# Seven block products for the query projection of a pair of heads

### What is the reference?

```python
h_q = (x @ w_q.T).reshape(b, lq, H, DH)
h_k = (key_value_states @ w_k.T).reshape(b, lk, H, DH)
h_v = (key_value_states @ w_v.T).reshape(b, lk, H, DH)
score = jnp.einsum('bqhd,bkhd->bhqk', h_q, h_k)
score = score + position_bias[None]
score = jax.nn.softmax(jnp.where(m, score, -jnp.inf), axis=-1)
score = jnp.where(m, score, 0.0)
attn = jnp.einsum('bhqk,bkhd->bqhd', score, h_v).reshape(b, lq, H * DH)
out = attn @ w_out.T
```

### What was edited?

From pair 2 on, the query projection of both heads by both halves of the queries, a 2 by 2 block product with the width in two halves, is done as seven products of blocks (Strassen's algorithm in Winograd's form). Four sums of blocks of the normalised input (`s_hi`, `s_lo`) are made once, in pairs 0 and 1, on VectorE and ScalarE. Four sums of weight blocks are made for each pair on GpSimd (`weight_sums`); one of them overwrites its block in place, the other three get their own high and low parts, 768 columns. Seven sums of products for each pair are done on VectorE (`query_sums`), in PSUM banks 0 and 4 and three buffers of 512. ScalarE copies two products instead of four. Units 0, 1 and 2 do two, three and two products, unit 3 none; there the transposes of the probabilities follow the key projection (late pairs) or three fills (early pairs). In all pairs but the first, the attended output is now split before the exponentials on ScalarE, and before the normalisation on VectorE. Key weights of pairs 1 to 5 are no longer loaded, and key weights are split in two halves. The cut below goes through the engines in this order: GpSimd, ScalarE, VectorE (from `query_sums`), TensorE (from `term`).

```diff
+        PRODUCTS = ("11", "22", "5", "6", "3", "7", "4")
...
+            def weight_sums(i):
+                w11, w21, w22, w12 = (block(WQ)[:, n * 256:(n + 1) * 256] for n in range(4))
+                t3, t2, t4 = (w_sum[:, n * 256:(n + 1) * 256] for n in range(3))
+                t1 = w12
+                pool.wait_ge(ld_w[WQ], i * 16 + 16)
+                pool.tensor_tensor(t3, w22, w12, ALU.subtract).then_inc(w_sum_s, 1)
...
+                pool.tensor_tensor(t1, w12, w11, ALU.subtract).then_inc(w_sum_s, 1)
...
+                pool.tensor_tensor(t2, w22, t1, ALU.subtract).then_inc(w_sum_s, 1)
...
+                pool.tensor_tensor(t4, w21, t2, ALU.subtract).then_inc(w_sum_s, 1)
...
-                    if u == 0:
-                        weight_lo(QK1, i)
-                weight_lo(WO, i)
+                    if u == 0 and keys:
+                        k_lo(i, 1)
+                    if u == 0 and not plain:
+                        q_sum_lo(i)
+                    if u == 1 and more and not then_plain:
...
+                        weight_sums(i + 1)
+                o_lo(i)
                 if more:
-                    weight_lo(QK0, i + 1)
-                    weight_lo(WV, i + 1)
+                    q_main_lo(i + 1)
+                    if then_keys:
+                        k_lo(i + 1, 0)
+                    v_lo(i + 1)
...
                 for u in range(4):
...
-                    act.wait_ge(q_done, i * 4 + (u + 1))
-                    copy(q, PS[0]).then_inc(q_s, 1)
+                    if plain:
+                        act.wait_ge(q_done, i * 4 + (u + 1))
+                        copy(q_buf[0], PS[0]).then_inc(q_s, 1)
+                    elif u == 0:
+                        act.wait_ge(q_done, q_count(i, 1))
+                        copy(q_buf[1], PS[0]).then_inc(q_s, 1)
+                    elif u == 1:
+                        act.wait_ge(q_done, q_count(i, 3))
+                        copy(q_buf[2], PS[4]).then_inc(q_s, 1)
                     if u > 0 or not first:
                         transposed(i, u)
                     if u == 0:
-                        weight_hi(QK1, i)
+                        if not early:
+                            k_high(i, 1)
+                        if not plain:
+                            q_sum_high(i)
                     elif u == 2:
-                        weight_hi(WO, i)
+                        o_high(i)
                     elif u == 3 and not last:
-                        weight_hi(QK0, i + 1)
+                        q_main_high(i + 1, then_plain)
                     if not early:
                         act.wait_ge(k_done, k_count(i) + (u + 1))
                         copy(k_own, PS[1].rearrange("p (a b) -> p a b", a=HB)).then_inc(k_s, 1)
+                    if u == 3 and then_keys:
+                        k_high(i + 1, 0)
...
+                    if not first:
+                        attended(i, u)
                     act.wait_ge(nmx_s, i * 4 + (u + 1))
...
-                    if not first:
-                        attended(i, u)
...
+                def query_sums(u):
+                    def add(n, o, a, b):
+                        dve.tensor_tensor(o, a, b, ALU.add).then_inc(q_sum_s, 1)
+                        return n
+
+                    qc, qu, qd = q_buf
+                    if u == 0:
+                        dve.wait_ge(q_done, q_count(i, 2))
+                        dve.wait_ge(q_s, q_copies(i, 1))
+                        add(1, qc, PS[4], qu)
+                    elif u == 1:
+                        dve.wait_ge(q_done, q_count(i, 4))
...
+                        add(2, qu, PS[0], qu)
+                        dve.wait_ge(q_s, q_copies(i, 2))
...
+                        add(3, qc, qu, qd)
+                        dve.wait_ge(q_done, q_count(i, 5))
...
+                        add(4, qc, PS[4], qc)
+                    else:
+                        dve.wait_ge(q_done, q_count(i, 6))
+                        add(5, qu, PS[0], qu)
+                        dve.wait_ge(q_done, q_count(i, 7))
...
+                        add(6, qc, PS[4], qu)
+                        add(7, qd, qd, qu)
+
                 for u in range(4):
+                    if not plain and u < 3:
+                        query_sums(u)
...
+                def term(ps, w, at, xh, xl):
+                    for c in range(2):
+                        col = slice(at * 256 + c * P, at * 256 + (c + 1) * P)
+                        last = split_mm(ps, w[0][:, col], w[1][:, col], xh[:, c, :], xl[:, c, :], c == 0, c == 1)
+                    last.then_inc(q_done, 1)
+
+                def query_0():
+                    pe.wait_ge(w_ready[Q_MAIN], i + 1)
+                    term(PS[0], qm, 0, xT_hi[:, 0:2, 0:HALF], xT_lo[:, 0:2, 0:HALF])
+                    pe.wait_ge(at_lo_s, i * 4 - 1)
+                    term(PS[4], qm, 1, xT_hi[:, 2:4, 0:HALF], xT_lo[:, 2:4, 0:HALF])
+
+                def query_1():
+                    pe.wait_ge(at_lo_s, i * 4)
+                    term(PS[4], qm, 3, s_hi[0], s_lo[0])
+                    pe.wait_ge(w_ready[Q_SUM], i - PLAIN + 1)
+                    term(PS[0], qt, 1, s_hi[1], s_lo[1])
+                    pe.wait_ge(q_s, q_copies(i, 2))
+                    term(PS[4], qm, 2, s_hi[3], s_lo[3])
+
+                def query_2():
+                    pe.wait_ge(q_sum_s, q_sums(i, 2))
+                    term(PS[0], qt, 0, s_hi[2], s_lo[2])
+                    pe.wait_ge(at_lo_s, i * 4 + 1)
+                    term(PS[4], qt, 2, xT_hi[:, 2:4, HALF:T], xT_lo[:, 2:4, HALF:T])
...
                 def scores(u):
-                    pe.wait_ge(q_s, i * 4 + (u + 1))
+                    if plain:
+                        pe.wait_ge(q_s, i * 4 + (u + 1))
+                    else:
+                        pe.wait_ge(q_sum_s, q_sums(i, (1, 4, 6, 7)[u]))
...
-                    project(u, 0)
-                    if u > 0 or not first:
-                        transpose_p(i, u)
+                    if plain:
+                        query(u)
+                    elif u == 0:
+                        query_0()
+                    elif u == 1:
+                        query_1()
+                    elif u == 2:
+                        query_2()
+                    if plain or u < 3:
+                        if u > 0 or not first:
+                            transpose_p(i, u)
...
                     if not early:
-                        project(u, 1)
+                        key(u)
+                    if not plain and u == 3 and not early:
+                        transpose_p(i, u)
...
-                    start, cut_at = (4, 6) if first and u == 0 else (0, 3)
+                    start, cut_at = (4, 6) if first and u == 0 else (0, 4 if early and not plain and u == 3 else 3)
                     for eighth in range(start, cut_at):
                         row_fills(u, eighth)
+                        if early and not plain and u == 3 and eighth == 2:
+                            transpose_p(i, u)
                     scores(u)
```

More of the change, by code:

```diff
@@ L48 @@
 TAKEN = -1.0e38
-QK0, QK1, WV, WO = range(4)
+WQ, WK, WV, WO = range(4)
+Q_MAIN, Q_SUM, K_0, K_1, V_ALL, O_ALL = range(6)
 BLK = 1024
@@ L62 @@
 EARLY = 5
+PLAIN = 2
 EARLY_TILES = 4 * EARLY
@@ L149, in gated_layers @@
         at_hi, at_lo = cut(R, 4096, 2, T), cut(R, 6144, 2, T)
-        w_hi = [R[:, 8192:9216], R[:, 12288:13312], R[:, 10240:11264], R[:, 14336:15360]]
-        w_lo = [R[:, 9216:10240], R[:, 13312:14336], R[:, 11264:12288], R[:, 15360:16384]]
+        qm_hi, qm_lo = R[:, 8192:9216], R[:, 9216:10240]
+        qt_hi, qt_lo = XN_R[:, 2048:2816], XN_R[:, 2816:3584]
+        w_hi = {WK: R[:, 12288:13312], WV: R[:, 10240:11264], WO: R[:, 14336:15360]}
+        w_lo = {WK: R[:, 13312:14336], WV: R[:, 11264:12288], WO: R[:, 15360:16384]}
+        w_sum = RAW2[:, 3328:4096]
+        s_hi = [cut(R, 0, 2, HALF), cut(R, 2048, 2, HALF), kw[:, 0], cut(XN_R, 0, 2, HALF)]
+        s_lo = [cut(R, 1024, 2, HALF), cut(R, 3072, 2, HALF), kw[:, 1], cut(XN_R, 1024, 2, HALF)]
+        s_raw = [XN[:, 4:6, :], XN[:, 6:8, :]]
+        S_FROM = (0, 1, 1, 0)
+        q_buf = [kraw[:, 0, :], kst[:, 2, :], XN[:, 7, :]]
         k_own = cut(F, 2048, HB, P)
-        q = kraw[:, 0, :]
         pT = kraw[:, 1, :].rearrange("p (b q) -> p b q", b=HB)
@@ L257, in gated_layers @@
         mask_ready = sem("mask_ready")
-        w_hi_s = [sem(f"w_hi{i}") for i in range(4)]
-        w_ready = [sem(f"w_ready{i}") for i in range(4)]
-        q_done, q_s = sem("q_done"), sem("q_s")
+        w_hi_s = [sem(f"w_hi{i}") for i in range(6)]
+        w_ready = [sem(f"w_ready{i}") for i in range(6)]
+        w_sum_s = sem("w_sum_s")
+        s_in, s_hi_s, s_ready = sem("s_in"), sem("s_hi_s"), sem("s_ready")
+        q_done, q_s, q_sum_s = sem("q_done"), sem("q_s"), sem("q_sum_s")
         k_done, k_s = sem("k_done"), sem("k_s")
@@ L306, in early_bank, with k_pairs, q_count, q_copies @@
```

(225 more changed lines are left out.)

22 lines of the change are left out of this document (12 added, 10 removed).

### Where does the old version spend its time?

One profiled execution on the slowest core, in us unless ns is written; L12 is line 12 of the kernel. 1 busy time (PEld: TensorE's weight loads), 2 busy tenths in 40 slices (PEclk: granted clock), 3 DMA queues, 4 the chain that ended last, 5 costly groups with the idle time before them and its releaser, 6 DMA issues.

```text
span 1142.6 us, 18108 instructions
## 1 busy us (share of the span) xinstructions
PE 1128.0 (99%) x6430; PEld 980.0 (86%) x6430; DVE 512.2 (45%) x1490; ACT 446.4 (39%) x1081; POOL 315.9 (28%) x191
## 2 busy tenths in 40 slices
PE   8999999999999999999999999999999998999998
PEld 7788888989989888888888888888888886888886
DVE  5745753343343333332223233223333346777675
ACT  4452254444444434343434343433344345222221
POOL 4250233243244132322323131313231320222121
PEclk9999999999999999999999999999999999999999
DMA  9250112222222110101112010101010021223211
GB/s 349 98 181 19 38 38 67 82 83 78 69 83 87 51 56 24 55 23 55 45 33 73 28 55 23 55 23 55 23 55 23 28 83 56 75 91 110 110 55 74
DMA packets 27290, 77.38 MB, mean 68 GB/s; under 512 B 3952, under 2 KB 6000, under 8 KB 27136
## 3 DMA queue, kind: packets, MB, share of 16 engines
q1 hardware_dynamic: 27056, 77.01, 20.7%
q10 hardware_dynamic: 208, 0.04, 0.0%
HBM read 69.69 MB, written 7.34 MB: 67 GB/s over the span
## 4 chain that ended last, share of the span: by engine, by line
PE 95%; DVE 2%; issue 1%; ACT 1%; POOL 0%; DVEq 0%; POOLq 0%; ACTq 0%
PE psum L1143 27%; PE psum L1145 26%; PE psum L1144 26%; PE psum L1370 5%; PE psum L1320 5%; PE psum L1286 2%; PE psum L1160 1%; PE psum L1167 1%; PE psum L1265 1%; DVE X L1131 0%; PE psum L1220 0%; PE psum L1219 0%; ACT XN L557 0%; DVE xT_lo L765 0%; ACT RAW L703 0%
## 5 line engine op out<-in xcount | busy, mean ns | idle before, releaser
L494 POOL TENSOR_TENSOR R<-RAW,R 128x1024 fp32r<-128x1024 f32 x64 | 153.3, 2396 | 382.0 <-ACT R L548 382.0
L1143 PE MATMUL psum<-xT_hi,R 128*128 128x512 f32 x432 | 169.5, 392 | 3.6 <-DVE xT_lo L765 3.6
L1007 DVE SCALAR_TENSOR_TENSOR X<-psum,gate,X 128x512 f32<-128x512 f32 x128 | 92.9, 746 | 169.7 <-PE psum L1145 169.7
L1144 PE MATMUL psum<-xT_lo,R 128*128 128x512 f32 x432 | 169.0, 391 | 0.0
L1145 PE MATMUL psum<-xT_hi,R 128*128 128x512 f32 x432 | 168.7, 391 | 0.0
L1020 DVE CUSTOM_DVE_ANT_0 RAW<-psum,RAW 128x128 f32<-128x128 f32 x256 | 59.3, 288 | 232.1 <-PE psum L1370 232.1
L1143 PE MATMUL psum<-R 128*128 128x512 f32 x376 | 151.1, 402 | 1.9 <-DVE R L765 1.9
L1143 PE MATMUL psum<-R,cT 128*128 128x256 f32 x512 | 148.3, 290 | 0.0
L1145 PE MATMUL psum<-R 128*128 128x512 f32 x376 | 146.9, 391 | 0.0
L1144 PE MATMUL psum<-R 128*128 128x512 f32 x376 | 146.6, 390 | 0.0
L1145 PE MATMUL psum<-R,cT 128*128 128x256 f32 x512 | 144.8, 283 | 0.0
(11 more groups left out here) (127 smaller groups left out, 1891.3 us busy)
## 6 DMA issues: line engine op xcount, KB each, us to landing
RAW<-in_weights SPq DMA_DIRECT2D x64, 512.0 KB, 4.2
RAW<-in_words SPq DMA_DIRECT2D x11, 773.0 KB, 4.4
RAW<-in_scales SPq DMA_DIRECT2D x11, 768.0 KB, 5.7
k_early<-kst SPq DMA_DIRECT2D x20, 256.0 KB, 2.1
kst<-k_early SPq DMA_DIRECT2D x20, 256.0 KB, 2.7
kraw<-in_weights SPq DMA_DIRECT2D x10, 256.0 KB, 4.1
RAW<-in_ctxT SPq DMA_DIRECT2D x4, 512.0 KB, 6.2
RAW<-in_ctx SPq DMA_DIRECT2D x1, 2048.0 KB, 13.4
```

The lines of the kernel that those rows point to most:

```text
L494: pool.tensor_tensor(w_lo[k], RAW1[:, k * BLK:(k + 1) * BLK], w_hi[k].bitcast(F32), ALU.subtract).then_inc(w_ready[k], 1)
L1007: dve.scalar_tensor_tensor(X[:, n, :], PS[fill_bank(i, k, first)], gate[:, 1:2], X[:, n, :], ALU.mult, ALU.add).then_inc(x_added, 1)
L1143: pe.matmul(o, wh, mh, start=first, stop=False)
L1144: pe.matmul(o, wh, ml, start=False, stop=False)
```

### How fast was the old version?

| | before |
|---|---|
| median of 3 runs | 1144.35 us (1143.97 to 1145.7) |
| the profiled execution's own time | 1144.36 us |
| its span | 1142.6 us |
| PE busy | 1128.0 us (99%) |
| DVE, ACT, POOL busy | 512.2, 446.4, 315.9 us (45%, 39%, 28%) |
| granted TensorE clock, mean | 0.998 |
| HBM traffic | 67 GB/s over the span |

### What was expected?

The prediction took the kernel as bound by TensorE (95% of the chain that ended last). 1144.4 - 19.2 (removed matmuls) + 3.5 (key copies) + 1 (value weights) = 1129.7, said as 1129 us, range 1124.5 to 1132.5.

### Faster or slower?

Slower: a run takes 0.72% more time than it did.

| | before | after |
|---|---|---|
| median | 1144.17 us (7 runs, 1143.63 to 1145.87) | 1152.53 us (7 runs, 1149.75 to 1154.91) |
| ratio to before | | 1.0072 (95% interval 1.0057 to 1.0086) |
| span of the profiled execution | 1142.6 us | 1150.0 us |
| PE busy | 1128.0 us | 1117.6 us |
| DVE, ACT, POOL busy | 512.2, 446.4, 315.9 us | 607.9, 445.8, 373.6 us |

A forecast was written before the change was run, and what follows sets the result against it.

The forecast's parts named there:

- The gain: TensorE, query projections: six fewer matmuls in each of 14 pairs, 84 at 0.229 us, save 19.2 us.
- The step that failed: VectorE, GpSimd and ScalarE: added sums cost nothing, as these helpers idle over half the span and scores come later.
- nearly late: Four early pairs: the value weights' low part loses the query product that covered it, costing 1 us together.
- The wait for the key copy in unit 3: Last unit of ten late pairs: scores wait for ScalarE's key copy behind next query weights, 0.35 us each, 3.5 in all.
- The way to "slower" that the prediction named: Second unit's scores wait over 1.37 us behind two copies, four sums; at 2 us in 14 pairs, 1158 us; slower 0.03.

### Why was the prediction wrong?

Predicted were 1129 us (1124.5 to 1132.5), measured were 1152.5: the prediction missed its direction.

The gain was right. Six matmuls fewer in each of 14 pairs were put at 84 x 0.229 = 19.2 us. With four orders changed (the copies of the input sums, the first key weights, the value weights and the key copy, all told below) and the products untouched, the kernel took 1124.7 us, 20.0 under the kernel before, and a late pair was 1.36 us shorter, six times 0.227.

The step that failed is this one: "All three helpers are idle for over half of the span, and each sum has another product, the transposes and three fills ahead of the scores that need it, so I count nothing for them." It looked at the sums that every pair makes and left out the four input sums that are made once, in pairs 0 and 1; and it judged an engine by its idle share where the order of its program decides. ScalarE was busy 39% of the span. But its copy of an input sum stood ahead of the copy of the next value weights, and waited 7.45 us there for VectorE: that sum is three instructions, 3.7 us, and VectorE starts it only after the softmax's normalisation, two additions to the output and a low part of 1.2 us. TensorE then stood 8.4 us for value weights that had been loaded well before. The other three such copies held up the copies of queries and of transposed probabilities in the next unit: 1.9 and 0.8 us of TensorE wait ahead of scores, 0.9 ahead of the product with the values. With the four copies alone moved to the end of the next unit, the same work took 1137.4 us instead of 1152.5. That 15.1 us is the main cause, and it is shown to be the order on ScalarE, not the load: VectorE's sums were all still there.

That ScalarE and VectorE take their queues strictly in order is what the Trainium skill states ("TensorE: Matmul & The Clock Gate", section "Architectural detail: the array is 16× 32×32, not 1× 128×128"). The trace agrees for ScalarE: the weights' copy began at 207.62 us, as the sum's copy drained, though its data had been there since before 130 us.

A second, smaller miss of the same kind: the key weights of pair 0 were split off from the query weights, and their low part was put on GpSimd behind an inverse root that waits 12.4 us for statistics. The first key projection waited 2.9 us. Moving that one instruction forward alone gave 1147.1 us, 5.4 less than 1152.5. The prediction did not mention the split of the key weights, which puts it at nothing, and did not look at pair 0.

The half clock made both dearer. In or after the waits the granted clock fell to 0.50, which is 1.2 GHz: its mean was 0.90 from 136 to 153 us, around the first keys, 0.75 and 0.74 from 200 to 210 and 210 to 220, in the long hole and behind it, and 0.91 from 220 to 240, behind the 1.9 us wait. Part of this fell on an engine that stood anyway; of the rest, the twelve key matmuls took 4.45 us where they take 2.72 at full clock, and the first 18 value matmuls after the hole took about 4.0 where 2.2 is usual. The Trainium skill ("TensorE: Matmul & The Clock Gate", Part 1) puts starts of 512-column matmuls 0.427 us apart at the low clock and 0.216 at the high; the trace has 0.43 and 0.23.

The value weights in pairs 2 to 5, the early ones with the products, were named as "nearly late", and this term was too small: 1 us for four pairs were said, 1.2 us in each of three were lost (42.2 us where 41.0 are needed). Splitting them at the start of unit 3 took 4.2 us off the kernel, about 3.5 of them by these distances.

The wait for the key copy in unit 3 was right, mechanism and size: ScalarE makes the next query weights before the key copy that the scores need; 0.35 us a late pair and 3.5 us in all were said, and making that copy before the query weights took 3.8 us off, 0.4 a pair.

The way to "slower" that the prediction named, scores of unit 1 waiting behind two copies and four dependent sums, is not what happened: in the early pairs from pair 2 on the distance from the scores of unit 0 to those of unit 1 is 12.0 us, the 10.66 of before and six more matmuls (unit 1 has three products, 18 matmuls, for the 12 of before), with no wait in it.

The sum that should have been written, with the measured sizes: 1144.2 - 19.2 + 3.8 for the key copies + 3.5 for the value weights + 15.1 for the sum copies + 5.4 for the first keys = 1152.8, against 1152.5 measured. That it closes to 0.3 us is partly luck: the two early moves together gave 19.9 and not 20.5, the value weights 4.2 and not 3.5, and the gain came out at 20.0 and not 19.2.

### What carries over to other kernels?

Price one-time preparation where it runs: for each new instruction on a helper, ask what it waits for and which instruction that the bottleneck needs next stands behind it in that engine's program. The idle share of the helper says nothing on this; a copy that nobody needed for a whole pair cost 8.4 us because of its place. When a change that removes work comes out slower, tabulate the distance between equal points of each round of the loop first: here it showed at once that every pair with the new products had become shorter and the two without them longer.

### What did the runs show of the hardware?

- In the kernel after, a wait of TensorE of 1.9 us was followed by a stretch at half clock (0.72 from 228 to 230 us, 0.50 from 230 to 232), and in the kernel before a wait of 2.4 us near the end as well (windows 961.5 to 964.9: 0.53), while the same wait of 2.4 us in the kernel after was followed by full clock (1.00). So such waits were followed by the low clock in some executions and not in others.
- Sums with two SBUF inputs on VectorE and GpSimd lengthened each other when they ran at the same time. With the copies of the input sums moved, an add of 1024 columns that takes 1.22 us in the kernel after took 2.20, and two mask additions on GpSimd that take 2.56 us in the kernel before took 4.48 (timeline, VectorE and GpSimd):

```profile
201.22 2.20 DVE L1156 TENSOR_TENSOR XN<-xT_hi 128x1024 f32<-128x1024 f32 x1
```

```profile
200.07 4.48 POOL L588 TENSOR_TENSOR RAW<-RAW 128x512 f32<-128x512 f32 x2
```

The Trainium skill ("SBUF — State Buffer", summary of rules) says that of two such operations the one issued second is blocked until the first is done; the trace is in line with that. It also bears on a 1.3 us wait of TensorE for the softmax that stayed in pair 1 when only those copies, or they and the first keys, were moved: splitting the value weights earlier put the mask additions ahead of VectorE's low part and second sum, which then took 5.8 instead of 7.9 us from the same start, and the wait was gone. No run moved the mask additions alone.
